# Row tiles of neighbouring product groups made adjacent, one GELU for the lower channels of a unit, and shorter GroupNorm chains, in a convolution block in fp16 halves

## The edit

- In `group`, layer 1's second half does its full products first and its half-row tiles last. The others keep tiles first.
- In `step` on TensorE, `group(g - 1, 1, 0)` stands ahead of `transposes(g, 0, 0)`, and the weight shift behind `group(g - 1, 1, 1)`.
- The transposes of the lower block fill one PSUM bank over both halves of a unit, and one GELU reads it, in the second half. The first half's high and low parts then cover two pieces of 224 columns, the second half's four (`PART`); the activations are laid out by pieces.
- GroupNorm's shift and layer 1's bias take fewer operations; the sign goes into a parameter (`low_row` is minus the row mask) and into a subtraction.
- The order of ScalarE, VectorE and GpSimd in `step`, and what is done ahead of the first step, are rearranged.

```diff
@@ -25,6 +25,7 @@
 W_SCALE = 64.0
 GN_EPS, LN_EPS = 1e-5, 1e-6
 BND = 6
+PART = (slice(0, 2), slice(2, 6))
 
 AA, CA_, AC_, CCB, CCD = range(5)
 TW = C + 2
@@ -36,7 +37,7 @@
 STATS_AHEAD = 2 * U + 3
 FIRST_H = {1: (7, -1), 2: (8, 9), 3: (10, -1), 4: (11, 12), 5: (13, -1)}
...
+                dst = hl[:, :, 0:UT].rearrange("p i (h t) -> p i h t", h=2)
-                        nc.tensor.matmul(hl[:, i, 0:UT], w[:, AA, :], act[:, i, :], start=(r == 0), stop=False,
+                        nc.tensor.matmul(dst[:, i], w[:, AA, :], act[:, i:4:2, :], start=(r == 0), stop=False,
...
-                    pe.wait_ge(s_ge_lo[0], 2 * g + h + 1)
+                    pe.wait_ge(s_ge_lo[0], 2 * (g + 1))
...
+                def tokens(act, rows, b, k):
+                    at = (k * TT, (2 * h + k) * TT)[n == 0]
+                    return act[rows, buf, (4 + h if b == 2 else 2 * h + b, b)[n == 0], at:at + TT]
+
...
+                row_tiles_last = n == 0 and h == 1
+
+                def row_tiles():
+                    for i in range(2):
+                        rows = slice(64 * i, 64 * i + 64)
+                        nc.tensor.matmul(dst[:, i, 0:2 * TW], ones[rows, :], bias_rows[n][rows, :, :],
+                                         start=not row_tiles_last, stop=False, skip_group_check=True)
                     for k in range(2):
-                        cols = slice((2 * h + k) * TT, (2 * h + k + 1) * TT)
                         for r, (act, w) in enumerate(terms):
-                            last = nc.tensor.matmul(dst[:, i, k * TW:k * TW + C], act[:, buf, i, cols], w[:, 3 * i, :],
-                                                    start=False, stop=(r == 2), skip_group_check=True)
-                    last.then_inc(s_mm[n], 1)
+                            for i in range(2):
+                                rows = slice(64 * i, 64 * i + 64)
+                                last = nc.tensor.matmul(dst[:, i, k * TW:k * TW + C], tokens(act, rows, 2, k),
+                                                        w[rows, 1 + i, :], start=False,
+                                                        stop=row_tiles_last and r == 2, skip_group_check=True)
+                                if row_tiles_last and k == 1 and r == 2:
+                                    last.then_inc(s_mm[n], 1)
+
+                def full_rows():
+                    for i in range(2):
+                        for k in range(2):
+                            for r, (act, w) in enumerate(terms):
+                                last = nc.tensor.matmul(dst[:, i, k * TW:k * TW + C], tokens(act, slice(0, 128), i, k), w[:, 3 * i, :],
+                                                        start=row_tiles_last and k == 0 and r == 0,
+                                                        stop=not row_tiles_last and r == 2, skip_group_check=True)
+                        if not row_tiles_last:
+                            last.then_inc(s_mm[n], 1)
+
+                if row_tiles_last:
+                    full_rows()
+                    row_tiles()
+                else:
+                    row_tiles()
+                    full_rows()
...
-                free("tp1")
+                if h == 0:
+                    free("tp1")
                 for k in range(2):
-                    last = nc.tensor.transpose(tp[:, 1, k * TT:(k + 1) * TT], z[n][:, 2 * h + k, CA:CA + 128],
+                    last = nc.tensor.transpose(tp[:, 1, h * HALF + k * TT:h * HALF + (k + 1) * TT], z[n][:, 2 * h + k, CA:CA + 128],
                                                ident[0:TT, 0:TT])
-                last.then_inc(s_tp[n], 1)
-                held["tp1"] = s_ge[n], done + 2
+                if h == 1:
+                    last.then_inc(s_tp[n], 1)
+                    held["tp1"] = s_ge[n], done + 2
...
             def step(g):
                 group(g, 0, 0)
@@ -443,17 +473,17 @@
                 h_c(h_unit(g, 0))
                 gn_means(gn2_pair(g), 1)
                 gn_means(gn1_pair(g), 0)
+                group(g - 1, 1, 0)
                 transposes(g, 0, 0)
-                group(g - 1, 1, 0)
                 l3_ab(g - 2)
                 transposes(g, 0, 1)
+                group(g - 1, 1, 1)
                 w1_shift(gn2_pair(g))
-                group(g - 1, 1, 1)
                 h_shift(h_shift_pair(g))
                 l3_c(g - 2)
                 h_ab(h_unit(g, 1))
+                h_c(h_unit(g, 1))
                 transposes(g - 1, 1, 0)
-                h_c(h_unit(g, 1))
 
             pe.wait_ge(s_cload, 16)
             pe.wait_ge(s_fill, 1)
@@ -509,51 +539,52 @@
...
             def gelu(g, n, h):
                 if not 0 <= g < N:
                     return
-                cols = slice(h * HALF, (h + 1) * HALF)
-                act.wait_ge(s_tp[n], 4 * g + 2 * h + 1)
+                act.wait_ge(s_tp[n], 3 * g + h + 1)
                 if g >= 1:
                     act.wait_ge(s_ge_lo[n], 2 * (g - 1) + h + 1)
-                nc.scalar.activation(ge[n][:, 0:2, cols], tp[:, 0, 0:2 * HALF].rearrange("p (b t) -> p b t", b=2), ACT.Gelu,
-                                     bias=par[:, 4 * n + 2:4 * n + 3], scale=par[:, 4 * n:4 * n + 1]).then_inc(s_ge[n], 1)
-                act.wait_ge(s_tp[n], 4 * g + 2 * h + 2)
-                nc.scalar.activation(ge[n][:, 2, cols], tp[:, 1, 0:HALF], ACT.Gelu,
-                                     bias=par[:, 4 * n + 3:4 * n + 4], scale=par[:, 4 * n + 1:4 * n + 2]).then_inc(s_ge[n], 1)
+                nc.scalar.activation(ge[n][:, 2 * h:2 * h + 2, :], tp[:, 0, 0:2 * HALF].rearrange("p (b t) -> p b t", b=2),
+                                     ACT.Gelu, bias=par[:, 4 * n + 2:4 * n + 3], scale=par[:, 4 * n:4 * n + 1]
+                                     ).then_inc(s_ge[n], 1)
+                if h == 1:
+                    act.wait_ge(s_tp[n], 3 * (g + 1))
+                    nc.scalar.activation(ge[n][:, 4:6, :], tp[:, 1, 0:2 * HALF].rearrange("p (b t) -> p b t", b=2),
+                                         ACT.Gelu, bias=par[:, 4 * n + 3:4 * n + 4], scale=par[:, 4 * n + 1:4 * n + 2]
+                                         ).then_inc(s_ge[n], 1)
 
             def gelu_hi(g, n, h):
                 if not 0 <= g < N:
                     return
-                cols = slice(h * HALF, (h + 1) * HALF)
-                act.wait_ge(s_ge[n], 4 * g + 2 * h + 2)
+                act.wait_ge(s_ge[n], 3 * g + (1, 3)[h])
                 if g >= 2:
                     if n == 0:
                         act.wait_ge(s_mm[1], K * (g - 2) + 2 * h + 2)
                     else:
                         act.wait_ge(s_l3, 2 * (g - 1))
-                nc.scalar.activation(ge_hi[n][:, g % 2, :, cols], ge[n][:, :, cols], ACT.Copy).then_inc(s_ge_hi[n], 1)
+                nc.scalar.activation(ge_hi[n][:, g % 2, PART[h], :], ge[n][:, PART[h], :], ACT.Copy).then_inc(s_ge_hi[n], 1)
 
             def step(g):
                 squares(g, 0, 0, 0)
                 squares(g, 0, 0, 1)
                 scaled_hi(xs_unit(g, 0), 0)
                 gelu(g - 2, 1, 1)
-                scaled_hi(xs_unit(g, 0), 1)
                 gelu_hi(g - 2, 1, 1)
                 squares(g, 0, 1, 0)
                 squares(g, 0, 1, 1)
+                scaled_hi(xs_unit(g, 0), 1)
+                scaled_hi(xs_unit(g, 0), 2)
+                squares(g - 1, 1, 0, 0)
                 gelu(g, 0, 0)
                 split_x1(g + 1, 0)
                 split_x1(g + 1, 1)
-                squares(g - 1, 1, 0, 0)
                 squares(g - 1, 1, 0, 1)
+                split_x1(g + 1, 2)
                 gelu_hi(g, 0, 0)
-                scaled_hi(xs_unit(g, 0), 2)
-                split_x1(g + 1, 2)
+                gelu(g, 0, 1)
+                squares(g - 1, 1, 1, 0)
+                squares(g - 1, 1, 1, 1)
                 scaled_hi(xs_unit(g, 1), 0)
                 scaled_hi(xs_unit(g, 1), 1)
                 scaled_hi(xs_unit(g, 1), 2)
-                gelu(g, 0, 1)
-                squares(g - 1, 1, 1, 0)
-                squares(g - 1, 1, 1, 1)
                 gelu_hi(g, 0, 1)
                 gelu(g - 1, 1, 0)
                 gelu_hi(g - 1, 1, 0)
...
             def gn_shift(q, n):
 
+
                 if q is None:
                     return
-                do = chain(q, n, 2)
                 dve.wait_ge(s_grs, gn_use(q, n) + 1)
                 scale = (gscale1[:, q % 2, :], gscale2[:, :])[n]
-                mu = gmu[:, 0, :]
-                if n == 1:
-                    do(nc.vector.tensor_tensor(gmu_b3[:, :], mu, b3, ALU.add))
-                    mu = gmu_b3[:, :]
-                for rows, cols in ((slice(0, 128), slice(0, 2)), (lower[0], slice(2, 3)), (lower[1], slice(3, 4))):
-                    for i in range(n + 1):
-                        nc.vector.scalar_tensor_tensor(out=gshift[n][rows, cols, i], in0=mu[rows, cols], scalar=-1.0,
```

(117 more changed lines are left out.)

16 lines of the change are left out of this document (7 added, 9 removed).

## What the kernel has to compute

```python
x = x + H(gn(x))        # gn: 32 groups of 6 channels, over channels and tokens; H: 192x192 corner of a 256 Hadamard matrix over 16
h = gn(x)               # tokens x channels from here on
h = gelu(layernorm(h @ W1.T + b1) * g1 + beta1)
h = gelu(layernorm(h @ W2.T + b2) * g2 + beta2)
x = x + (h @ W3.T + b3)
```

## Where the time went without the edit

| | us |
|---|---|
| median of 3 executions (1045.45 to 1048.05) | 1047.11 |
| the profiled execution's own time | 1043.52 |
| its span | 1041.7 |
| TensorE matmul busy | 932.8 (90%) |
| ScalarE busy | 890.1 (85%) |
| VectorE busy | 868.4 (83%) |
| GpSimd busy | 612.5 (59%) |
| chain that ended last: TensorE, VectorE | 68%, 22% |
| TensorE's matmuls waited, 120 to 1000 us, all causes | 34.7 |
| 950 to 965 us: TensorE, ScalarE busy | 14.08, 14.41 |

### Profiler output for the unedited kernel

The page is one execution under the profiler, slowest core; times in us unless marked ns, Lnnn a source line. Parts: engine busy times, 40 slices in busy tenths (PEclk is TensorE's granted clock), DMA queues, the critical chain, the costliest instruction groups (busy, mean ns, idle before and its releaser), DMA issues.

```text
span 1041.7 us, 25024 instructions
## 1 busy us (share of the span) xinstructions
PE 932.8 (90%) x9384; PEld 638.9 (61%) x9384; DVE 868.4 (83%) x1553; ACT 890.1 (85%) x2821; POOL 612.5 (59%) x477
## 2 busy tenths in 40 slices
PE   0637898999998999999998999999999999999995
PEld 0216565666666666666765666666676666677662
DVE  6798999998999899999899989999889877854542
ACT  0727887899988998899988998889998999899992
POOL 0533654566665667556665667566665666666662
PEclk9967999999999999999999999999999999999997
DMA  9524021132222222222322232222101111011111
GB/s 288 158 78 109 28 81 55 54 107 77 85 81 81 81 81 86 77 85 78 107 71 74 85 94 81 81 81 81 54 31 52 34 50 54 28 54 55 54 46 62
DMA packets 49080, 80.66 MB, mean 77 GB/s; under 512 B 5568, under 2 KB 48704, under 8 KB 48832
## 3 DMA queue, kind: packets, MB, share of 16 engines
q1 hardware_dynamic: 48960, 79.06, 24.8%
HBM read 40.51 MB, written 38.54 MB: 76 GB/s over the span
## 4 chain that ended last, share of the span: by engine, by line
PE 68%; DVE 22%; POOL 3%; ACT 2%; issue 2%; SPq 1%; DMA 1%; POOLq 0%; ACTq 0%; DVEq 0%
PE tm L415 18%; PE tp L427 9%; PE tm L409 8%; PE tm L402 5%; PE hl L351 5%; PE hl L315 4%; DVE z L871 3%; PE hl L373 3%; PE tp L433 3%; PE hl L356 3%; PE hl L368 3%; DVE X L745 3%; DVE bn L720 3%; DVE x_lo L861 2%; PE hl L320 2%; DVE xs_lo L736 2%
## 5 line engine op out<-in xcount | busy, mean ns | idle before, releaser
L626 POOL TENSOR_TENSOR ge_lo<-ge,ge_hi 128x672 f16<-128x672 f32 x224 | 334.5, 1494 | 131.4 <-ACT ge_hi L532 131.4
L617 POOL TENSOR_TENSOR rs<-ssq,neg_half 112x4 f32<-112x4 f32 x224 | 246.6, 1101 | 228.0 <-ACT z L503 228.0
L503 ACT ACTIVATE z<-tm 112x194 f32<-112x194 f32 x896 | 284.3, 340 | 29.0 <-PE tm L415 29.0
L871 DVE TENSOR_TENSOR z<-tm,rs 112x768 f32<-112x768 f32 x224 | 212.6, 949 | 55.7 <-POOL rs L617 54.2
L516 ACT ACTIVATE ge<-tp,par 128x448 f32<-128x448 f32 x224 | 163.6, 731 | 53.6 <-PE tp L427 45.6
L503 ACT ACTIVATION_READ_ACCUMULATOR z<-tm 112x1 f32 x896 | 194.9, 217 | 0.0
L532 ACT ACTIVATE ge_hi<-ge 128x672 f16<-128x672 f32 x224 | 174.4, 778 | 2.2
L427 PE MATMUL tp<-cst,z 112*128 112x112 f32 x896 | 134.9, 273 | 14.8 <-DVE z L871 13.0
L745 DVE SCALAR_TENSOR_TENSOR X<-hl,h_bias,X 128x448 f32<-128x448 f32 x161 | 105.0, 678 | 50.4 <-PE hl L320 42.3
L427 PEld LDWEIGHTS tp<-cst,z 112*128 112x128 f32 x896 | 89.5, 142 | 87.8 <-issue 59.6
L494 ACT ACTIVATE x_hi<-X,gscale 128x448 f16<-128x448 f32 x168 | 106.8, 671 | 21.2 <-DVE gscale L819 21.2
(11 more groups left out here) (138 smaller groups left out, 2181.5 us busy)
## 6 DMA issues: line engine op xcount, KB each, us to landing
X<-x SPq DMA_DIRECT2D x56, 448.0 KB, 3.7
out<-X SPq DMA_DIRECT2D x56, 448.0 KB, 2.7
X<-x SPq DMA_DIRECT2D x112, 112.0 KB, 3.7
out<-X SPq DMA_DIRECT2D x112, 112.0 KB, 2.8
X<-weights SPq DMA_DIRECT2D x1, 1024.0 KB, 12.2
cst<-consts SPq DMA_DIRECT2D x1, 704.0 KB, 9.7
X<-biases SPq DMA_DIRECT2D x1, 192.0 KB, 2.5
par<-params SPq DMA_DIRECT2D x1, 6.5 KB, 1.6
```

The source lines that it names most:

```text
L503: last = nc.scalar.activation(z[n][:, 2 * h + k, i * TW:(i + 1) * TW], tm[h][:, i, k * TW:(k + 1) * TW], ACT.Square, scale=float(C) ** -0. ...
L617: nc.gpsimd.tensor_tensor(rs[n][:, 2 * h:2 * h + 2, :], ssq[n][:, 2 * h:2 * h + 2, :], neg_half[0:TT, 0:4].rearrange("p (i k) -> p i k", i=2),
L626: nc.gpsimd.tensor_tensor(ge_lo[n][:, g % 2, :, cols], ge[n][:, :, cols], ge_hi[n][:, g % 2, :, cols], ALU.subtract).then_inc(s_ge_lo[n], 1)
L871: nc.vector.tensor_tensor(z[n][:, 2 * h:2 * h + 2, 0:2 * C].rearrange("p k (i o) -> p i k o", i=2), tm[h][:, :, 0:2 * TW].rearrange("p i ( ...
```

## Measured

Run time went down by 3.4%.

The kernel after takes 1011.54 us (median of 4, 1008.03 to 1013.28) against 1047.58 us before (median of 4). The ratio is 0.9655, with a 95% interval from 0.9626 to 0.9685: 36 us off, where 18 were forecast and 1014 was the lower end of the range.

What follows compares the result with a forecast made beforehand. TensorE was taken to set the pace; 6 + 9 + 3 + 2 = 20 us off 1047 gave 1027, stated as 1029 us because the second half's GELU, copy and low part grow and row-tiles-last signals late; range 1014 to 1045.

Steps and rivals of the forecast that it cites:

- The direction: Whole kernel: faster 0.85, same 0.06, slower 0.09.
- what bounds the kernel: Ordinary unit: TensorE sets the pace, its records filling a 16.6 us stretch, with ScalarE busy for 16.30 us.
- The waits at the borders of pairs: Borders of image pairs: fewer links and the later weight shift take about 9 us of TensorE's 10.0 us wait for hl.
- The strongest way to the other side: Longer low-part chain: layer 3 or transposes wait 0.4 us in each of 56 units, 22 us, giving 1050; slower 0.09.
- The tile changes: TensorE, full matmuls to or from half tiles: one fewer in 48 units, two in the last eight, about 6 us.
- The GELU: ScalarE: one 448-column GELU replaces two of 224, saving 39 us, mostly under TensorE; 2 us counted near the end.
- The chains ahead of the first unit: Before the first unit: shorter chains for layer 1's bias and the second GroupNorm's scale, waited for 5.0 us each, give 3 us.

## Looking back

### Why the prediction was wrong

**The direction and what bounds the kernel: right.** The kernel became faster, and TensorE fills the ordinary unit before (15.78 us) and after (15.60). Of the 36 us, 18 were forecast.

**The waits at the borders of pairs, given 9 us: this is the step that failed.** Of TensorE's waits (34.7 us between 120 and 1000 us) the prediction priced only the 10.0 us ahead of the weight shift, and put the others at the borders at nothing. From 180 us up to the last units all waits went, 21.1 us to none: 8.5 us ahead of the weight shift, 6.3 ahead of H's product and 4.8 ahead of layer 3's last part, which were not in the sum, and 1.5 for x_lo. What remains in the kernel after (21.6 us between 120 and 1000 us) lies in the first pairs and in the last units. The unit with the weight shift went from 19.70 to 16.47 us in most pairs (about 20 us over all seven), and the unit with the first GroupNorm's shift from 17.18 to 15.60, four times (6 us); of the 30 us between the two profiled spans, 26 lie there, where 9 were forecast.

**The main cause of the 36 us** is the shorter GroupNorm and bias chains, together with the two pieces of work that could be put later because of them (TensorE's weight shift behind the product group; the first GroupNorm's shift behind layer 3's residual). Put into the kernel before and nothing else, chains and moves give 1015.9 us against 1047: 31 of the 36 us. The chains alone give 1033.2 us, 14 off, and the wait ahead of H's product goes with them. The moves alone give 1066.9 us, 20 slower, but on top of the short chains they take 17 more off. With the long chains put back into the kernel after, it takes 1053.3 us, 42 slower. The moves take TensorE's waits for the residual and leave the bias little time before it is needed; the short chain uses it, the long one misses.

**Why a miss costs so much** was not in the prediction at all. The long chain is only 1.2 to 1.7 us longer. But with it in the kernel after, two small VectorE operations, with both inputs in SBUF, meet GpSimd's two subtractions (2.87 us together) and last until these end: 3.66 us for 0.83 us of work. TensorE stands for 3.9 us, and its granted clock is 0.50 for some 5 us after it. Holding GpSimd's two subtractions until the bias was written, with the long chains left in, brought the kernel from 1053.3 to 1024.9 us. The same hold-up stood in the profile before: in the unit of the first GroupNorm's shift three tiny operations took 2.42 us in place of 0.42 and ended with GpSimd's subtraction, and TensorE waited 1.20 us behind them; in the unit of the weight shift an xs_lo operation took 1.89 us in place of 0.68, and TensorE waited 1.05 us behind it. So some 11 of the 21.1 us of waits (4.8 and 6.3) stood behind an operation held up. Over the trace of before such excess sums to 23.5 us of VectorE's time, after it to 2.8. That GpSimd causes it was tested by holding GpSimd back only with the long chains; for the kernel before it is read from the times at which the operations start and end. The Trainium skill has a rule for it on its page SBUF — State Buffer, section "Who interferes with whom": a VectorE instruction that has two SBUF inputs contends for a shared pair of ports with a GpSimd instruction that reads SBUF, one in a two-port mode contends too, and whichever issues first blocks the other for its whole length. By that rule, the trace agrees, in the 3.66 us and in what holding GpSimd back returned.

**The strongest way to the other side, that the longer low-part chain makes layer 3 wait in every unit: did not come.** Ordinary units have no wait. The last two units alone, where nothing else fills TensorE, took 3.2 us longer, of which the GELU's merging accounts for 2.0 (with it undone they took 24.0 in place of 26.0).

**The tile changes, 64 times 0.10 us or 6 us: near in sum (4.4 us by putting the tile order of before back, 1015.9 us), which is partly luck, as the parts were wrong.** Where the row tiles stand behind the full products, TensorE after reads (start, duration, line):

```profile
482.38 0.25 PE L434 MATMUL tm<-w_hi,x_lo 128*112 128x192 f16 x1
482.55 0.37 PE L418 MATMUL tm<-bias,ones 64*112 64x388 f16 x2
...
483.18 0.25 PE L424 MATMUL tm<-w_hi,x_lo 64*112 64x192 f16 x2
483.35 0.36 PE L337 MATMUL hl<-xs_hi,h 128*128 128x448 f16 x1
...
484.05 0.36 PE L342 MATMUL hl<-xs_lo,h 128*64 128x448 f16 x2
484.33 0.37 PE L418 MATMUL tm<-bias,ones 64*112 64x388 f16 x2
...
484.95 0.25 PE L424 MATMUL tm<-w_hi,ge_lo 64*112 64x192 f16 x2
485.13 0.29 PE L434 MATMUL tm<-w_hi,ge_hi 128*112 128x192 f16 x1
485.26 0.25 PE L434 MATMUL tm<-w_lo,ge_hi 128*112 128x192 f16 x1
```

Each change costs 0.09 us: full to row tiles 0.17 for 0.08, row tiles to H's product (L424 to L337) 0.17 for 0.08, column to row tiles (L342 to L418) 0.28 for 0.19. One change fewer was counted, and an ordinary unit gained 0.17 us, not 0.10. Part of the rest is the second full start, 0.13 behind the first where row tiles came before it (485.13 to 485.26), in place of 0.08; the 448-column product that now stands there does not have it. With the tile order of before the ordinary unit is 15.78 us again. The last units were given 0.20 us each; there TensorE does not set the length, and the new tile order costs 0.30 us each (14.42 against 14.12). TensorE waits 1.1 us there for z in each of them. That it is the later finish of the row-tiles-last group is likely and was not tried. The Trainium skill, TensorEngine Tiling (Array Packing), section "Key Properties", says that a change of tiling mode drains TensorE; the trace agrees, with 0.09 us for each, column to row tiles included.

**The GELU, given 2 us: no effect in sum.** ScalarE was spared 40 us of work (121.0 to 81.1 us busy), and with it undone the kernel takes 1011.55 us in place of 1011.54. The gain that was forecast is there, 0.24 us in each of seven units near the end (14.66 to 14.42), and the 2.0 us lost in the last two units cancel it.

**The chains ahead of the first unit, given 3 us: at most half, and not shown.** The first layer 3 starts 1.5 us earlier (120.3 to 118.8 us). But with the long chains put back into the kernel after it started at 117.2 us, earlier still, and with GpSimd held back besides at 120.1 us; each is one execution, so these 1.5 us can't be put down to the chains.

### What to carry to other kernels

Before pricing the waits of a tuned kernel, look for small VectorE operations that last longer than others of their shape and at what GpSimd does then; one that was held up 2.8 us here, with TensorE idle behind it, lengthened its unit by 4.3 to 5.3 us (22.0 to 23.0 against 17.70). Price a move and a shortening together: a piece put later pays (17 us here) only if what hangs on it is fast enough, and costs (20 us) if not.

### What the runs showed of the hardware that was not expected

The same two VectorE operations take 0.83 or 3.66 us, by whether GpSimd is in its two subtractions beside them; nothing in the rows marks this as a wait, as the operation only counts as busy longer. With the two moves alone it was a group of operations with one tensor input that took 3.61 us in place of 0.89. GpSimd's power on 112 x 4 elements, where no subtraction followed at once, did no such thing: in the trace of before 78 VectorE operations with both inputs in SBUF start beside such a power, most of them of 128 x 4 elements or fewer, and none lasts over 0.1 us longer than usual; after, nine xs_lo operations of 128 x 448 do so too, and in the border of after, the bias operation runs at its usual 0.62 us beside one.

```profile
542.19 0.26 DVE L872 CAST b_hi<-b_row 128x192 f16<-128x192 f32 x1
542.48 0.62 DVE L873 SCALAR_TENSOR_TENSOR bias<-b_hi,par,b_row 128x384 f16<-128x384 f16 x1
```

```profile
542.49 1.01 POOL L648 TENSOR_TENSOR rs<-ssq,neg_half 112x4 f32<-112x4 f32 x1 [1.44 <-ACT z L533]
543.46 1.98 POOL L656 TENSOR_TENSOR ge_lo<-ge,ge_hi 128x896 f16<-128x896 f32 x1
```

The bias is done at 543.10 us and the subtraction (L656) starts at 543.46: the kernel after clears it by 0.36 us.
